# Two tail buffer sets, attention by four heads with values accumulated over key tiles, and a new order of steps

**Profile.** The page is one execution under the profiler, slowest core; times in us unless marked ns, Lnnn a source line. Parts: engine busy times, 40 slices in busy tenths (PEclk is TensorE's granted clock), DMA queues, the critical chain, the costliest instruction groups (busy, mean ns, idle before and its releaser), DMA issues.

```text
span 573.7 us, 7103 instructions
## 1 busy us (share of the span) xinstructions
PE 470.6 (82%) x2692; PEld 284.8 (50%) x2692; DVE 363.6 (63%) x640; ACT 208.0 (36%) x385; POOL 115.6 (20%) x99
## 2 busy tenths in 40 slices
PE   5977999988899788979894889879899897981555
PEld 2631544446655344558543335548455476551344
DVE  2458677854447997542448898673749655569754
ACT  0420447653423434631401445533446531130101
POOL 8210121110003231020005130040006301033310
PEclk9995899999978896998858799999999988686659
DMA  6799872950006040220042040010070000060001
GB/s 238 246 314 310 298 241 67 285 131 0 1 19 148 0 112 1 69 80 1 0 118 47 2 107 7 2 55 1 0 166 2 2 1 0 17 149 0 1 0 37
DMA packets 23043, 46.95 MB, mean 82 GB/s; under 512 B 2369, under 2 KB 18657, under 8 KB 20833
## 3 DMA queue, kind: packets, MB, share of 16 engines
q1 hardware_dynamic: 21874, 44.94, 27.8%
q10 hardware_dynamic: 1136, 1.57, 0.9%
HBM read 31.66 MB, written 14.68 MB: 81 GB/s over the span
## 4 chain that ended last, share of the span: by engine, by line
PE 56%; DVE 30%; ACT 6%; issue 4%; DMA 3%; POOL 1%; SPq 0%; DVEq 0%; ACTq 0%; POOLq 0%
PE pW L429 12%; DVE mx L942 8%; PE pMX L456 6%; PE pW L566 6%; PE pO L491 5%; PE pW L603 4%; PE pW L575 4%; PE pST L472 4%; PE pW L505 4%; DVE Kst L907 3%; DVE A L907 3%; PE pW L545 2%; PE pW L437 2%; DMA Kst<-maskrow 2%; ACT probs L698 2%
## 5 line engine op out<-in xcount | busy, mean ns | idle before, releaser
L942 DVE TENSOR_REDUCE mx<-pMX 128x1 f32<-128x512 f32 (+1 forms) x192 | 122.2, 683 | 29.0 <-PE pMX L456 27.5
L698 ACT ACTIVATE probs<-pST 128x512 f32<-128x512 f32 x192 | 104.4, 599 | 57.7 <-PE pST L472 56.4
L456 PE MATMUL pMX<-Kst,Qst 97*128 97x512 bf16 (+1 forms) x256 | 75.4, 367 | 28.7 <-DVE mx L942 26.1
L491 PE MATMUL pO<-probs,Vn 128*32 128x256 f32 x768 | 63.7, 404 | 1.5 <-ACT oTs L705 1.1
L472 PE MATMUL pST<-Qst,Kst 99*128 99x256 bf16 x384 | 60.4, 280 | 0.0
L456 PEld LDWEIGHTS pMX<-Kst,Qst 97*128 97x128 bf16 x256 | 21.6, 100 | 74.5 <-DVE mx L942 58.8
L472 PEld LDWEIGHTS pST<-Qst,Kst 99*128 99x128 bf16 x384 | 33.0, 100 | 33.4 <-ACT probs L698 16.4
L505 PE MATMUL pW<-hT,Wkq 128*128 128x256 f32 (+1 forms) x96 | 33.8, 510 | 7.8 <-DMA Wkq<-w_kq 7.2
L907 DVE TENSOR_TENSOR_SCAN A<-WD,COL,A 128x256 f32<-128x256 f32 x48 | 33.1, 749 | 0.0
L820 POOL TENSOR_TENSOR A<-A 128x1024 bf16<-128x1024 f32 x8 | 17.0, 2130 | 74.9 <-ACT A L716 74.9
L505 PEld LDWEIGHTS pW<-hT,Wkq 128*128 128x128 f32 x96 | 20.3, 215 | 19.9 <-issue 10.2
(11 more groups left out here) (238 smaller groups left out, 743.3 us busy)
## 6 DMA issues: line engine op xcount, KB each, us to landing
Kst<-k_stack SPq DMA_DIRECT2D x8, 1152.0 KB
A<-v_rows SPq DMA_DIRECT2D x6, 1024.0 KB, 9.1
k_stack<-A SPq DMA_DIRECT2D x8, 576.0 KB, 3.4
k_stack<-A SPq DMA_DIRECT2D x8, 384.0 KB, 3.2
Qst<-q_stack SPq DMA_DIRECT2D x8, 384.0 KB
hT<-hT SPq DMA_DIRECT2D x3, 768.0 KB, 4.8
q_stack<-A SPq DMA_DIRECT2D x16, 128.0 KB, 3.4
Wsq<-w_sq SPq DMA_DIRECT2D x1, 2048.0 KB, 20.0
```

Source lines behind the costliest of these rows:

```text
L456: last = mm(pMX[n % 2][:, at:at + hi - lo], Qst[s][0:R_MASK + 1, h, qt * P:(qt + 1) * P], Kst[s][0:R_MASK + 1, h, lo:hi], start=True, stop ...
L491: last = mm(pO[32 * j:32 * j + 32, 0:TQ], Vn[b % 2][:, at:at + 32], probs[(n + hh) % UNITS_P][:, i, :], start=stage == 0, stop=stage == 2)
L698: act_fn(probs[n % UNITS_P][:], pST[n % ST_BANKS][:], ACT.Exp).then_inc(exp_done, 1)
L942: v.tensor_reduce(dst, src, AX.X, ALU.max).then_inc(max_done, 1)
```

**Timings so far.**

- median of 3 runs: 575.89 us (570.0 to 577.11)
- the profiled execution: 575.82 us, its span 573.7 us
- busy: TensorE, VectorE, ScalarE, GpSimd: 470.6, 363.6, 208.0, 115.6 us
- mean granted TensorE clock: 0.874 of full speed

**Computes.**

```
q = (latents @ q_w + q_b);  kv = concat([ctx, latents]) @ kv_w + kv_b
attn = where(mask, einsum('bkhd,bnhd->bhkn', q, k) / DH, -inf)
h = einsum('bhkn,bnhd->bkhd', softmax(attn), v) @ out_w + out_b + latents
x = gelu(rmsnorm(h) @ mlp_w1 + mlp_b1) @ mlp_w2 + mlp_b2 + latents
xa = ln(x); sx = shifted(xa) - xa
xm_j = xa + sx * (stack_j + tanh((xa + sx * maa_x) @ maa_w1) @ maa_w2_j)   # j in k, w, v, r, g
per step: out = r . (u * k v^T + s);  s = k v^T + w * s
x1 = x + groupnorm(out) * silu(xg @ Wg.T) @ Wo.T
out = x1 + sigmoid(xr2 @ Wfr.T) * (relu(xk2 @ Wfk.T)^2 @ Wfv.T)
```

**Patch.** Two Tail sets of equal kind now exist, used in turn (TAIL_SET = 0, 1, 0, 1), each with its own rows and with an area "four" that serves KT, RT, WD, VT, the MLP's U and the attention output osb. KV, PR and the mixes of both sets lie in A, so mix_v and the read-back of v of a tail wait for wkv of the tail before it. Step x waits for out of the tail two before, as do sq (for the output DMA) and the first oq of a batch (for kk).

Stacks hold four heads in five buffer pairs (16 loads of three DMAs, half as large); the two rows of maxima go out as four small DMAs. An exp step takes one key tile of four heads, and a pv step puts those four heads into the four strips of pO, accumulated over the six key tiles: there are 96 of each as before, but 16 copies to oTs, and oq is four transposes with the identity in place of 16 matmul instructions with pick. The mask row is made on four partitions in place of one. The list has 753 steps, in a new ORDER.

```
-LEAD = 5
-PAIRS = NH // 2
+QUADS = NH // 4
+STAGES = NK // P
+STACKS = 5
+TAIL_SET = (0, 1, 0, 1)
...
 def exp_stream():
     out = []
-    for tp in range(B * PAIRS):
-        for stage in range(3):
...
+    for g in range(B * QUADS):
+        for nt in range(STAGES):
+            out.append(("exp", g, nt))
+            if g or nt:
+                out.append(("pv",) + ((g, nt - 1) if nt else (g - 1, STAGES - 1)))
+            if nt == 0 and g and g % 2 == 0:
+                out.append(("unit", "oq", g // 2 - 1))
+    return out + [("pv", B * QUADS - 1, STAGES - 1), ("unit", "oq", 2 * B - 1)]
...
-ORDER = ("k7 v4 s k4 v2 m17 s m10 k3 m2 v m x m3 s x2 m2 x3 m x m2 x m k3 x m3 x m5 k x3 m k2 m x3 m3 x2 s m2 x2 k3 m2 "
-         "x5 m3 k m x2 m x m3 x2 m2 x2 m2 x3 m2 x2 m4 x4 m2 x m2 x2 m2 x m 0 x4 m2 x2 0 m3 0 m x m3 0 m v 07 s 04 v 02 "
-         "x2 m2 0 m x2 03 m 03 x m2 x2 011 m2 03 m2 02 v m x m3 x3 04 m3 x 05 x m2 x8 m6 x 04 m x m x 0 x2 02 m2 05 x2 "
-         "m s m x5 0 m2 02 x4 03 m2 02 x s x m x4 m2 0 x4 02 m2 03 x m2 x m 1 m 1 x 14 v 16 x 13 m v2 13 x2 14 x 15 m4 "
-         "12 m2 112 m8 16 x3 m2 x4 s x7 m2 x m3 13 x3 1 m2 13 x m3 14 m2 12 x6 1 x6 m 1 m2 12 m 1 x3 m2 1 x2 m3 1 m x3 "
-         "14 x m 1 x 13 x5 m2 22 m 3 m2 2 m4 x 23 m2 2 m 26 m2 x 23 m2 x5 24 x2 m2 2 m 22 m x3 m 2 m 24 x 22 m2 x m x4 "
-         "29 x5 25 x3 2 x3 22 x8 22 x11 2 33 24 33 22 35 25 32 2 36 24 33 23 330 22 311 22 35 2 32 2 34 ")
+ORDER = ("k7 v4 s2 v k4 m3 v m9 s m15 k s v m6 x k2 m k m s k2 m x2 m x2 m2 x m2 x2 m2 k3 m2 x2 s x m x m x2 m2 x m3 "
+         "x2 m4 x3 m4 k x2 k m6 x2 m2 x3 m2 x4 m4 s x4 m3 x5 m2 x4 m2 s x s m3 x6 m2 04 k 0 x 02 m x m2 x 0 k 04 m2 04 "
+         "x m x3 s 04 m v m 03 m2 x2 03 m x2 m4 03 m2 x4 0 m2 0 m x2 m2 1 0 s x3 02 m3 x2 m3 x 05 m7 03 v x4 02 x4 m2 "
+         "x8 0 m3 02 x m x4 02 v x3 s m2 x m x3 m 02 x 0 m 0 s 13 m 0 m2 13 m3 03 15 04 m2 13 0 1 m2 1 02 12 m x v2 02 "
+         "1 x 12 0 m 14 0 x2 0 1 02 m2 x m 12 s m2 13 m 12 0 m2 1 m 1 x2 m s 13 m7 1 x2 14 0 x2 m6 x 13 m2 x5 v x5 12 "
+         "m x3 m3 x m x7 13 s 12 m3 12 x2 m2 0 1 x5 14 m x7 0 2 1 x2 m3 2 12 22 x m x m4 x2 1 23 12 m3 22 m2 23 12 m2 "
+         "23 m 13 x2 23 1 22 12 3 2 x 22 m x3 25 x m2 26 x m 2 x 2 x2 28 x3 22 x25 22 x5 22 33 22 3 22 32 22 3 22 34 "
+         "23 32 2 33 22 34 23 38 22 324 23 311 2 35 2 34 2 32 ")
...
-        Kst = [KstAll[:, i] for i in range(3)]
...
+        Kst = [sb(f"Kst{i}", [P, 4, NK], BF16) for i in range(STACKS)]
...
+        Qst = [sb(f"Qst{i}", [P, 4, TQ], BF16) for i in range(STACKS)]
...
+                rows = [rows_of(n + str(i)) for n in ("xob", "xb2", "Z", "T", "SX", "G2", "TH")]
...
+                four = sb(f"four{i}", [P, 4, C, TQ])
+                self.KT, self.RT, self.WD, self.VT = (four[:, k] for k in range(4))
+                self.U = four[:, :, :, :].rearrange("p k c t -> p (k c) t")
+                self.osb = self.KT
...
-                region = [wide[:, k * S * TQ:(k + 1) * S * TQ].rearrange("p (j t) -> p j t", j=S) for k in range(3)]
+                region = [A[:, k * S * TQ:(k + 1) * S * TQ].rearrange("p (j t) -> p j t", j=S) for k in range(3)]
...
-                    if hf >= 3:
-                        sp.wait_ge(st_ready, 24 * (hf - 2))
+                    if g >= STACKS:
+                        sp.wait_ge(st_ready, 2 * STAGES * (g - STACKS + 1))
...
                     for part, r in ((0, R_HI), (1, R_LO)):
-                        sp.dma_start(Qst[s][r:r + 1, :, :], mT[part * HH:(part + 1) * HH, :]).then_inc(m_in[hf % 2], 16)
+                        for k in range(2):
+                            sp.dma_start(Qst[(2 * hf + k) % STACKS][r:r + 1, :, :],
+                                         mT[part * HH + 4 * k:part * HH + 4 * k + 4, :]).then_inc(m_in[hf % 2], 16)
...
-                    if b == B - 1:
-                        ready(sp, "vp2", b)
-                    elif b >= 1:
-                        sp.wait_ge(did["fo"], b)
...
+                    if b >= 2:
+                        sp.wait_ge(did["fo"], b - 1)
...
-                    taken(sp, "down", b)
+                    else:
+                        ready(sp, "wkv", b - 1)
...
-                    for hh in range(2):
-                        for i in range(2):
-                            at = ((2 * stage + i) * NH + 2 * pair + hh) * VW
-                            j = 2 * hh + i
-                            last = mm(pO[32 * j:32 * j + 32, 0:TQ], Vn[b % 2][:, at:at + 32],
-                                      probs[(n + hh) % UNITS_P][:, i, :], start=stage == 0, stop=stage == 2)
+                    for j in range(4):
+                        at = (nt * NH + 4 * quad + j) * VW
+                        last = mm(pO[32 * j:32 * j + 32, 0:TQ], Vn[b % 2][:, at:at + 32],
+                                  probs[(n + j // 2) % UNITS_P][:, j % 2, :], start=nt == 0, stop=nt == STAGES - 1)
...
                         for qt in range(QT):
-                            for p in range(4):
-                                at = (qt * 4 + p) * 64
-                                last = mm(bk[:, at:at + 64], oTs[:, p, qt * P:(qt + 1) * P], pick[:],
-                                          start=True, stop=True)
+                            for g in range(2):
+                                at = (qt * 2 + g) * P
+                                last = nc.tensor.transpose(bk[:, at:at + P], oTs[:, g, qt * P:(qt + 1) * P], ident[:])
...
                         if b >= 2 and part == 0:
-                            taken(dve, "oT", b - 2)
+                            ready(dve, "kk", b - 2)
...
+                        if name == "mix_v":
+                            if b == 0:
+                                dve.wait_ge(kq_out, SPILLS * 16 * B)
+                            else:
+                                ready(dve, "wkv", b - 1)
```

More of the change, by code:

```diff
@@ L84, in stack_stream @@
 def stack_stream():
-    return [("stack", hf) for hf in range(2 * B)]
+    return [("stack", g) for g in range(B * QUADS)]
 def kq_stream():
@@ L172, in build @@
         bfull = sb("bfull", [P, P])
-        pick = sb("pick", [P, 2 * 32])
         Wkq = sb("Wkq", [P, 2, C, E])
@@ L203, in build @@
         mT = sb("mT", [2 * HH, TQ], BF16)
-        oTs = sb("oTs", [P, 4, TQ])
+        oTs = sb("oTs", [P, 2, TQ])
         rsum = sb("rsum", [P, QT, HH])
-        osb = [sb(f"osb{i}", [P, QT, E]) for i in range(2)]
         def rows_of(name):
@@ L280, in build @@
         kq_out = sem("kq_out")
-        stack_in = [sem(f"stack_in{i}") for i in range(3)]
+        stack_in = [sem(f"stack_in{i}") for i in range(STACKS)]
         max_ready, max_done = sem("max_ready"), sem("max_done")
@@ L293, in build @@
         v_out, v_in = sem("v_out"), [sem(f"v_in{c}") for c in range(C)]
-        out_done = sem("out_done")
+        out_done = [sem(f"out_done{i}") for i in range(2)]
         names = ("xob xb sq rr1 rs1 z gelu0 gelu1 st1 mv1 rr2 rs2 z2 c0 sx xin mix_v mix_k mix_w mix_r mix_g "
@@ L306, in tail_of @@
         def tail_of(step):
-            return TAILS[step[0] in ("unit", "post") and step[1] in TAIL_NAMES and step[2] == B - 1]
+            return TAILS[TAIL_SET[step[2]] if step[0] in ("unit", "post") and step[1] in TAIL_NAMES else 0]
         def tiles(ap):
@@ L459, in _ @@
                 elif kind == "exp":
-                    _, tp, stage = step
-                    hf = tp // 4
-                    s = hf % 3
-                    if tp % 4 == 0 and stage == 0:
-                        pe.wait_ge(m_in[hf % 2], 32 * (hf // 2 + 1))
-                    for hh in range(2):
-                        n = 2 * (3 * tp + stage) + hh
-                        h = (2 * tp + hh) % HH
+                    _, g, nt = step
+                    hf = g // 2
+                    s = g % STACKS
+                    if g % 2 == 0 and nt == 0:
+                        pe.wait_ge(m_in[hf % 2], 64 * (hf // 2 + 1))
+                    for u in range(2):
+                        n = 2 * (STAGES * g + nt) + u
                         if n >= ST_BANKS:
@@ L475, in _ @@
                 elif kind == "pv":
-                    _, tp, stage = step
-                    b, pair = divmod(tp, PAIRS)
-                    if pair == 0 and stage == 0:
+                    _, g, nt = step
+                    b, quad = divmod(g, QUADS)
+                    if quad == 0 and nt == 0:
                         taken(pe, "vp2", b)
@@ L691, in _ @@
                 if kind == "exp":
-                    _, tp, stage = step
-                    if tp >= 1:
-                        act.wait_ge(pv_done, 3 * (tp - 1) + stage + 1)
-                    for hh in range(2):
-                        n = 2 * (3 * tp + stage) + hh
+                    _, g, nt = step
+                    at = STAGES * g + nt
+                    if at >= UNITS_P // 2:
+                        act.wait_ge(pv_done, at - UNITS_P // 2 + 1)
+                    for u in range(2):
+                        n = 2 * at + u
```

(4 more changed lines are left out.)

121 lines of the change are left out of this document (47 added, 74 removed).

**Predicted.** TensorE was taken to bound most stretches, VectorE the scans. From 575.8 us, less 27.5 (stretches) and 2.5 (start), plus 2 (step x 0), less 2 (rule weighed), gave 545.8, forecast 546 us, range 528 to 570.

**Outcome.** Run time went down by 5.8%.

The kernel after took **539.85 us** (median of 4 runs, 534.28 to 540.09) against 572.94 for the kernel before beside it (567.46 to 577.11): **0.942 of the time, 95% interval 0.937 to 0.946**, faster. The forecast was 546 us, 528 to 570. The profiled execution took 539.65 us. A few disturbed runs with a lower granted clock are left out of every ratio here, but not out of the medians.

The account below looks back on a forecast made before the run.

Parts of the forecast that it names:

- The stretches: From m0 to oq 7: 397.7 us falls to 370.2, a gain of 27.5, from seven cheaper oqs and better filled scans.
- one factor: Stretches from m0 to oq 7: time is 1.23 times the larger of TensorE's and VectorE's sums, bounds 1.15 to 1.34.
- Signs: Trace marks of being right: tail 0 and 1 mixes above clock 0.9, oq 0.5 us, last exp near 424 us.
- rival 3: Mixes: fillers keep the clock at 1.00 and the factor falls to 1.15; 521 us, up to 532; chance 0.10.
- The start, 2.5: First stack load: half the keys and queries ahead of it, so first max fill sooner; gain 2.5 us, 0 to 5.
- A rule weighed, 2: Between kv1 and kv0, tails 0 and 1: seven maxima spare VectorE the wait on GpSimd; gain 2 us, 0 to 5.
- Edits at nothing: Extra DMAs, fewer copies, smaller memory fills, the mask on four partitions and most new waits: costed at 0 us.
- Refills: Stack loads: 24 more refill DMAs, 0.32 to 0.77 us of SyncE issue each, spread over the run; costed at 0.
- Copies: ScalarE: the 16 copies to oTs that fall away are worth 0, at most 3 us.
- Step x 0's loss of 2 us: Right before oT 0 and behind refill 8: proj 0 may wait for x; loss 2 us, 0 to 5.
- The end, 0: Behind oq 7: cheaper oq, diag 2 moved there; 0 us, 5 either way for the order of tail 2's rest.
- Rival 1: Tails 0 and 1: chains stay in series, wkv 0 to mix_v 1 stays at 46.7 us; 564 us, chance 0.28.

Follow-up runs that it names:

- E12: Kernel after with the old order of steps and oq's old matmul count (16 instructions); 566.1 us, 0.992 of before.
- E1: Kernel after with the old order of steps, each refill of eight heads cut into two of four; 557.9 us, 0.977 of before.
- E2: Kernel after, new order kept, with each oq transpose made as two fp32 matmuls as before; 552.7 us, 0.960 of before.
- E5: Kernel after with the product kv1 of tails 2 and 3 moved from GpSimd to VectorE; 536.0 us, 0.937 of before.
- E6: E4 with kv1 on VectorE in all four tails; 548.3 us, 0.953 of before.
- E11: Kernel after with each of the 11 refills put half way to the first max fill that reads it; 538.7 us, 0.945 of before.
- E10: Kernel after with each of the 16 copies into oTs cut into two of 64 partitions; 546.2 us, 0.960 of before.
- E4: Kernel after with the seven max fills between kv1 and kv0 of tails 0 and 1 moved behind ruk and first scans; 554.7 us, 0.969 of before.

**Why the prediction was right, point by point.**

- **The stretches.** Right in sum: 370.2 us predicted, 367.9 measured. By the times the two parts of the 27.5 hold as well, each to 4 or 5 us: 10.6 (8.6 x 1.23) for seven oqs against 8.8 to 10.7 for all eight (E12 and E1, E2), and 17.0 (13.8 x 1.23) for the scans with TensorE's work beside them against 18 to 20 for the order as a whole. By the traces the first holds in the new order only; in the old one the seven oqs gave 2 to 5 us, and the end 8.1 (E12, E1). The larger sum times one factor also gave single stretches: mix_v 0 to kv1 31.1 (31.4 measured), kv1 to wkv 0 39.6 (38.8), wkv 0 to mix_v 1 33.3 (31.7), kv1 to wkv 1 38.7 (36.9), to oq 7 44.8 (43.1). Three miss, and cancel: m0 to oq 1 66.5 (70.9), mix_v 1 to kv1 24.2 (27.9, at a clock of 0.79) and wkv 1 to mix_v 2 58.2 (52.7). In the first the count of steps gave TensorE 2.8 us less and its busy time fell by 0.5; what fills the rest stays open. That one factor serves has luck in it: over the prediction's own table the old stretches run from 0.94 (kv1 to wkv 0, 27.8 for 29.6) to 1.69 (mix_v 1 to kv1, 23.8 for 14.1), wider than the 1.15 to 1.34 that it took as bounds; the new ones run from 1.11 to 1.42.
- **Signs.** An oq takes 0.50 us, start to start, (105.36 to 105.86 in after). The 1.1 us estimated from the Trainium skill (TensorE: Matmul & The Clock Gate, Part 4: PE-mode transpose) did not come: the trace of after has 273 ns as the duration of one transpose, but four in a row overlap and take 0.50. ruk of tail 1 took 0.87. The mixes of tail 0 ran at a clock of 0.97, but those of tail 1 at 0.79 (0.64 in the earlier trace rows), not above 0.9: that sign was wrong, and rival 3 did not come about. The last exp step stands ahead of oq 7, which came at 423.0 (424 forecast).
- **The start, 2.5.** The first max fill came 3.3 us earlier (34.90 for 38.16), but m0 only 0.6 in the profiled execution, 2.9 to 3.4 in E5, E6 and E11, and at most 1.7 in E10, E2 and E4. The mechanism was right; that the v unit behind the third fill can eat the gain at half clock was not seen.
- **A rule weighed, 2.** In size not contradicted: the lock is worth 1 to 6 us over tails 0 and 1 (E4 and E6), where 2, between 0 and 5, was put. What was missed is that the place of the same seven maxima gives more, 7 to 12, whoever multiplies kv1. It was not a term of its own: it sat inside the stretches, whose sum supposes that the fills do not queue behind ruk and the scans.
- **Edits at nothing.** Refills: right (E11). Copies: the 16 fewer saved no wait (8.2 and 8.3 us), as forecast; but E10's loss, 3 to 17 us by the ratios, speaks against the reason given, that ScalarE's spare time covers them, and its trace does not show the way. Step x 0's loss of 2 us can't be found in the stretch in which it stands, 34.5 us where the factor gave 34.4.
- **The end, 0.** Off by 5.4 us, just past the bound of 5. Line by line against before, 1.3 are the cheaper oq, since diag 2 went into a wait of 0.81 us ahead of oT 3 and its 0.88 cost nothing. The clock, which was not seen, gave 1.9 at proj 3 (1.99 us in place of half clock) and 1.5 in the last 10 us ahead of mix_v 3; 0.8 lie behind that.
- **Rival 1** is answered by the stretch from wkv 0 to mix_v 1: 31.7 us, not 46.7. Of its signs zT of tail 1 waited, for 1.69 us. The next stretch did take 27.9, near the rival's 28.6, but with TensorE busy for 25.5 of it at a clock of 0.79, not waiting.

So the sum was 6 us too high: 5.4 are the end, and of the rest the stretches with what stands in them gave 2.3 more and the start 1.9 less.

**What to carry to other kernels.**

Count what each engine does between marks, take the larger sum and the factor that the old stretches show. For a new order of known work that gave most single stretches within 2 us here, three missed by 4 to 6, and the old stretches scatter about the factor by more; so trust the sum and not each line. Then check, for each filler step, what stands ahead of it in the queue of the engine that drains it: fills whose reductions stand behind a long chain stopped TensorE whoever held the chain up. When two kernels are compared, read the stretch in which the edit acts, and set aside the stretches in which both have the same steps: here those differed by up to 9 us with the clock, and that could pass for the edit's worth.
